# Top-2 expert choice: pairwise comparison of the logits instead of two searches over the gates

### What does this kernel compute?

```python
x1 = _layer_norm(x + attn_out, ln1_w, ln1_b)
gates = softmax(x1 @ gate_w.T + gate_b, axis=-1)          # 8 gates for each row
_, top_idx = top_k(gates, 2)                              # ties go to the earlier expert
top_gates = take_along_axis(gates, top_idx, axis=-1)
expert_outputs = einsum('bsd,efd->bsef', x1, expert_w) + expert_b
moe_out = sum(take_along_axis(expert_outputs, top_idx[..., None], axis=2) * top_gates[..., None], axis=2)
return _layer_norm(x1 + moe_out, ln2_w, ln2_b)
```

### What does the change do?

The two chosen experts of a row are found from its 8 logits `gl`: for each expert, the number of experts that stand ahead of it is counted with one 8 x 8 comparison per row (256 elements on each partition), a mask of the pairs whose second expert has the lower number, two sums and a subtraction, and compared with a constant for each expert. The shifted logits go to `ga`, where the exponential works in place, so that `gl` stays as it was. Only the last step, `pick3`, waits for the exponential; the division by the sum comes last. The estimates of the four turns in the scheduler change, and so do their dependences. One constant array `iota8` is replaced by two (`earlier8`, 64 columns, and `bars8`, 8 columns).

```diff
-              "pick0": ("DVE", 1.3, 0.1), "pick1": ("DVE", 1.4, 0.1), "pick2": ("DVE", 1.4, 0.1), "pick3": ("DVE", 1.0, 0.1),
+              "pick0": ("DVE", 0.8, 0.1), "pick1": ("DVE", 0.9, 0.1), "pick2": ("DVE", 0.3, 0.1), "pick3": ("DVE", 0.9, 0.1),
...
-        out[x("pick0")] = [x("exp"), last("e1", 2)]
-        for c in range(1, 4):
-            out[x(f"pick{c}")] = [x(f"pick{c - 1}")]
+        out[x("pick0")] = [x("gate"), last("e1", 2)]
+        out[x("pick1")] = [x("pick0")]
+        out[x("pick2")] = [x("pick1")]
+        out[x("pick3")] = [x("pick2"), x("exp")]
...
-                    act.activation(ga[:, :, :], gl[:, :, :], ACT.Exp).then_inc(gates_exp, 1)
+                    act.activation(ga[:, :, :], ga[:, :, :], ACT.Exp).then_inc(gates_exp, 1)
...
-                        tt(gl[:, :, :], gl[:, :, :], wide(gsum), ALU.subtract).then_inc(gates_shifted, 1)
+                        tt(ga[:, :, :], gl[:, :, :], wide(gsum), ALU.subtract).then_inc(gates_shifted, 1)
...
                 if c == 0:
+                    second = gl[:, :, :].unsqueeze(2).broadcast_to([P, TH, NE, NE])
+                    first = gl[:, :, :].unsqueeze(3).broadcast_to([P, TH, NE, NE])
+                    link(tt(ge[:, :, :, :], second, first, ALU.is_ge))
+                    pairs8 = earlier8[:, :].rearrange("p (e j) -> p e j", j=NE).unsqueeze(1).broadcast_to([P, TH, NE, NE])
+                    link(tt(ge[:, :, :, :], ge[:, :, :, :], pairs8, ALU.mult))
+                if c == 1:
+                    dve.tensor_reduce(gr[:, 0, :, :], ge[:, :, :, :], AX.X, ALU.add)
+                    link(dve.tensor_reduce(gr[:, 1, :, :], ge[:, :, :, :].rearrange("p t e j -> p t j e"), AX.X, ALU.add))
+                    link(tt(gr[:, 0, :, :], gr[:, 0, :, :], gr[:, 1, :, :], ALU.subtract))
+                if c == 2:
+                    link(tt(gmask[:, :, :], gr[:, 0, :, :], over_tiles(bars8, TH), ALU.is_lt))
+                if c == 3:
                     dve.wait_ge(gates_exp, n + 1)
                     link(dve.tensor_reduce(gsum[:, :], ga[:, :, :], AX.X, ALU.add))
                     link(dve.reciprocal(gsum[:, :], gsum[:, :]))
-                    link(tt(ga[:, :, :], ga[:, :, :], wide(gsum), ALU.mult))
-                    link(dve.tensor_copy(gb[:, :, :], ga[:, :, :]))
-                    link(dve.tensor_reduce(gsum[:, :], gb[:, :, :], AX.X, ALU.max))
-                if c in (1, 2):
-                    if c == 2:
-                        link(dve.tensor_reduce(gsum[:, :], gb[:, :, :], AX.X, ALU.max))
-                    link(tt(g[:, :, :], gb[:, :, :], wide(gsum), ALU.is_equal))
-                    link(tt(g[:, :, :], g[:, :, :], over_tiles(iota8, TH), ALU.mult))
-                    link(dve.tensor_reduce(gidx[:, :], g[:, :, :], AX.X, ALU.min))
-                    one = gmask if c == 1 else g
-                    link(tt(one[:, :, :], over_tiles(iota8, TH), wide(gidx), ALU.is_equal))
-                    if c == 1:
-                        link(dve.scalar_tensor_tensor(out=gb[:, :, :], in0=gmask[:, :, :], scalar=-2.0,
-                                                      in1=gb[:, :, :], op0=ALU.mult, op1=ALU.add))
-                if c == 3:
-                    link(tt(gmask[:, :, :], gmask[:, :, :], g[:, :, :], ALU.add))
-                    tt(g[:, :, :], ga[:, :, :], gmask[:, :, :], ALU.mult).then_inc(G_ready, 1)
+                    link(tt(gmask[:, :, :], ga[:, :, :], gmask[:, :, :], ALU.mult))
+                    tt(g[:, :, :], gmask[:, :, :], wide(gsum), ALU.mult).then_inc(G_ready, 1)
                     dve.wait_ge(G_ready, n + 1)
```

More of the change, by code:

```diff
@@ L626, in build @@
 def build(nc, x_d, wqkv_d, bqk_d, bv_d, wr_d, br_d, win_d, binqk_d, binv_d, wo_d, bo_d, wg_d, bg_d, we_d, be_d,
-          l1w_d, l1b_d, l2w_d, l2b_d, cos_d, sin_d, pairs_d, ident_d, seen_d, later_d, headsum_d, iota8_d, pick_rows_d, count_d, out_d):
+          l1w_d, l1b_d, l2w_d, l2b_d, cos_d, sin_d, pairs_d, ident_d, seen_d, later_d, headsum_d, earlier8_d, bars8_d, pick_rows_d, count_d, out_d):
     ctx = ExitStack()
@@ L675, in build @@
         sin = sb("sin", [P, T, HE // 2])
-        iota8 = sb("iota8", [P, NE])
+        earlier8 = sb("earlier8", [P, NE * NE])
+        bars8 = sb("bars8", [P, NE])
         qs = [sb(f"qs{i}", [P, HALF], F32R) for i in range(RING)]
@@ L753, in build @@
         ga = sb("ga", [P, TH, NE])
-        gb = sb("gb", [P, TH, NE])
+        gr = sb("gr", [P, 2, TH, NE])
+        ge = sb("ge", [P, TH, NE, NE])
         gmask = sb("gmask", [P, TH, NE])
-        gidx = sb("gidx", [P, TH])
         gsum = sb("gsum", [P, TH])
@@ L853, in build @@
         BROADCAST = [(binv, binv_d), (br, br_d), (bo, bo_d), (bg, bg_d), (l1w, l1w_d), (l1b, l1b_d),
-                     (l2w, l2w_d), (l2b, l2b_d), (iota8, iota8_d)]
+                     (l2w, l2w_d), (l2b, l2b_d), (earlier8, earlier8_d), (bars8, bars8_d)]
         n_first = len(FIRST)
@@ L2114, in host_arrays @@
         "headsum": (head[:, None] == np.arange(H)[None, :]).astype(np.float32),
-        "iota8": np.arange(NE, dtype=np.float32) - NE,
+        "earlier8": np.tril(np.ones((NE, NE), np.float32), -1).reshape(-1),
+        "bars8": np.arange(NE, dtype=np.float32) - (NE - 3),
         "pick_rows": (np.arange(P)[:, None, None] % ROWS // 2 == np.arange(NG)[None, :, None]).astype(np.float32).repeat(P, axis=2),
```

### What does the profiler show before the change?

One profiled execution on the slowest core, in us unless ns is written; L12 is line 12 of the kernel. 1 busy time (PEld: TensorE's weight loads), 2 busy tenths in 40 slices (PEclk: granted clock), 3 DMA queues, 4 the chain that ended last, 5 costly groups with the idle time before them and its releaser, 6 DMA issues. The chain is left out here.

```text
span 795.4 us, 15483 instructions
## 1 busy us (share of the span) xinstructions
PE 677.4 (85%) x5568; PEld 259.3 (33%) x5568; DVE 399.0 (50%) x1113; ACT 653.0 (82%) x738; POOL 324.4 (41%) x635
## 2 busy tenths in 40 slices
PE   5689979888899989988899879989997989899644
PEld 3333323333334333333233323333333323233322
DVE  6363453356445552555236643564534673552684
ACT  1599977899899988899799987999996898997441
POOL 3352235223733334234554444343572532434343
PEclk9699998999999997999999989999997999999885
DMA  7856276535666433424354525334553541320010
GB/s 194 272 193 225 71 237 237 140 108 200 209 206 229 146 108 106 127 81 139 117 204 146 170 98 147 99 109 154 171 173 109 162 146 55 84 80 2 0 40 28
DMA packets 76999, 109.84 MB, mean 138 GB/s; under 512 B 13784, under 2 KB 28256, under 8 KB 76896
## 3 DMA queue, kind: packets, MB, share of 16 engines
q1 hardware_dynamic: 72944, 107.32, 42.5%
q10 hardware_dynamic: 3952, 1.30, 0.7%
HBM read 60.91 MB, written 47.68 MB: 137 GB/s over the span
## 5 line engine op out<-in xcount | busy, mean ns | idle before, releaser
L1501 ACT ACTIVATE probs<-scores,shift 128x1024 f32<-128x1024 f32 x576 | 601.2, 1126 | 78.1 <-PE scores L1306 74.4
L1577 POOL TENSOR_SCALAR_AFFINE_SELECT probs<-probs 128x256 f32<-128x256 f32 (+1 forms) x448 | 199.7, 464 | 388.0 <-ACT probs L1501 387.6
L1331 PE MATMUL acc<-probs,v 128*9 128x512 f32 (+3 forms) x3072 | 321.2, 506 | 12.1 <-ACT num L1426 10.3
L1306 PE MATMUL scores<-qs,ks 32*128 32x512 f32 (+3 forms) x1536 | 184.9, 434 | 39.8 <-ACT probs L1501 36.8
L1306 PEld LDWEIGHTS scores<-qs,ks 32*128 32x128 f32 x1536 | 83.1, 189 | 252.3 <-ACT probs L1501 166.4
L1331 PEld LDWEIGHTS acc<-probs,v 128*9 128x9 f32 x3072 | 59.2, 101 | 134.3 <-issue 73.2
L1624 DVE TENSOR_TENSOR prod<-side,G 128x512 f32<-128x512 f32 x44 | 30.4, 691 | 95.4 <-PE side L1272 80.2
L1272 PE MATMUL side<-we,x1T 128*128 128x512 f32 x92 | 53.5, 664 | 3.7 <-DVE shift L1765 2.4
L1426 ACT ACTIVATE num<-acc 128x512 f32<-128x512 f32 x64 | 38.2, 596 | 7.8 <-PE acc L1331 7.7
L1558 POOL TENSOR_TENSOR moe<-psum 128x256 f32<-128x256 f32 x32 | 23.7, 742 | 39.0 <-DVE psum L1624 28.8
L1533 POOL TENSOR_TENSOR rstd<-rstd,expo 128x4 f32<-128x4 f32 x32 | 34.5, 1077 | 2.7
(11 more groups left out here) (189 smaller groups left out, 616.9 us busy)
## 6 DMA issues: line engine op xcount, KB each, us to landing
ks<-k_dram SPq DMA_DIRECT2D x96, 256.0 KB, 4.4
q_dram<-part SPq DMA_DIRECT2D x64, 256.0 KB, 3.2
qs<-q_dram SPq DMA_DIRECT2D x64, 256.0 KB, 3.2
num_dram<-num SPq DMA_DIRECT2D x60, 256.0 KB, 3.4
k_dram<-part SPq DMA_DIRECT2D x30, 256.0 KB, 3.8
xrow<-in_x SPq DMA_DIRECT2D x16, 256.0 KB, 4.3
nat<-num_dram SPq DMA_DIRECT2D x15, 256.0 KB
rdenb<-rden_dram SPq DMA_DIRECT2D x15, 256.0 KB
```

The costliest lines, as they stand in the source:

```text
L1306: ins = pe.matmul(dst, ks[u][r, kt // TH, (kt % TH) * P:(kt % TH + 1) * P], qs[u][r, q0:q0 + w], start=True, stop=not shifted)
L1331: ins = pe.matmul(acc[h * VW:h * VW + VC, q0:q0 + w], v9[V_OF[k]][:, kt, :, HG * hg + h], src, start=(s == 0), stop=last, skip_group_check ...
L1501: act.activation(dst, src, ACT.Exp, bias=shift[:, column(st):column(st) + 1], scale=SCALE).then_inc(probs_raw, 1)
L1577: ins = pool.affine_select(out=blocks, in_=blocks, compare_op=ALU.is_ge, fill=0.0, base=a - 1, pattern=[[0, blocks.shape[1]], [1, P]], cha ...
```

### What were the times without the change?

| | before |
|---|---|
| median of three runs, us | 794.54 |
| profiled execution, its own time, us | 797.25 |
| its span in the trace, us | 795.4 |
| mean granted TensorE clock, share of full | 0.941 |
| TensorE matmul busy, us | 677.4 (85%) |
| ScalarE busy, us | 653.0 (82%) |
| VectorE busy, us | 399.0 (50%), 1113 instructions |
| GpSimd busy, us | 324.4 (41%) |

### What did the forecast say?

ScalarE and TensorE were taken to bound the attention stream, most of the span. About 3 us counted off the last half gave 791.0 us, with up to 3 us more left open; range 787.0 to 795.5 us.

### Faster or slower?

The kernel now needs 0.62% less time.

The changed kernel took 789.42 us, the median of 17 runs (783.29 to 794.73), against 794.54 us before (17 runs in the same comparison, 789.62 to 797.97). The ratio is 0.9938, with a 95% interval of 0.9912 to 0.9964: about 5 us, or 0.6%, faster.

What follows compares the result with a forecast made beforehand.

Steps and rivals of the forecast that it cites:

- The cost of the instructions: Each pick: 17 short VectorE instructions become 10, about 3.0 us instead of 3.7, so 0.7 us a half.
- The start beside the exponential: Last half: six of ten pick instructions need no exponential and can run from 761.5 us; more gain than the 0.7 us.
- I count 3 us: Last half, behind the stream: G ready near 767 us instead of 770.17, some 3 us earlier, and what follows it too.
- Mostly hidden: Beside the attention stream: the picks' first seven uses run on VectorE mostly hidden; no gain was counted there.
- One or two microseconds either way: All along the stream: the scheduler's new estimates move jobs, expected to cost or save one or two microseconds.
- TensorE's clock: Last eight expert matmuls, 0.82 us each against 0.45 earlier: shorter TensorE idle time could take off up to 3 us, left open.

### Why was the prediction right in time and only partly in cause?

The main cause of the 5 us is the new pick on VectorE (the comparison of logits in place of two searches), and by the profiles most of it was gained beside the attention stream, not behind it: in the old order of turns the stream is 6.5 us shorter, the stretch behind it 0.7 to 2.0 us. With the comparison in the old order of turns (the scheduler's list as it was before the change) the kernel took 0.9919 of the time before (0.9890 to 0.9948), that is all of the gain of the whole change (0.9938, 0.9912 to 0.9964). With the comparison only in the six halves beside the stream the ratio was 0.9963 (0.9940 to 0.9985), with it only in the last two 0.9984 (0.9951 to 1.0017). The new order with the old searches gave 0.9969 (0.9939 to 0.9999); on top of the comparison it added nothing that could be measured. What is shown is that replacing the pick's code brings the gain. How much of it is fewer and other instructions, and how much is stops of VectorE that came out shorter with other code, is not: at both places where the gain can be seen such a stop is part of it, and no run moved the code without changing the pick.

**The time.** 791.0 us were predicted, with 787.0 to 795.5 as the range; 789.42 us came. That it would be faster, by less than 1%, was right. In part that is luck: the term for the last half was too large, the term beside the stream was put at nothing, and the two errors offset each other.

**The cost of the instructions.** The sum for a pick was four instructions of 256 elements at 0.43 us and six small ones, 3.0 us instead of 3.7. Measured over eight halves, the medians of the four are 0.43, 0.54, 0.41 and 0.62 us, the last being the sum that reads with a stride of 8 elements: 2.0 us instead of 1.7. The pick saves about 0.4 us by that sum, not 0.7; VectorE's busy time fell by 3.1 us over eight halves, 0.39 us each.

**The start beside the exponential.** The prediction made this the larger part: six of ten instructions can run before the exponential ends. In the trace the exponential of the last half ends at 758.98 us and the first instruction that needs it starts at 763.47 us, so nothing waits; but with the searches in the same order VectorE waited only 0.30 us for the exponential. In the last half the overlap itself is worth that little. Beside the stream, which the prediction did not look at, the searches in that order waited 1.2 to 3.5 us for the exponential in five halves, and the comparison in none; what that cost the stream was not measured apart. In the old order only one wait of 0.96 us goes. What held up the picks of the last half before, from 761.5 to 763.65 us, were other turns that stood ahead of them. From the start of the shift to the start of the last instruction of G the searches in the new order took 6.9 us and the comparison 5.9 us, and in the old order 8.1 us and 7.8 us (6.9 us from one kernel, the others alike in two or three).

**"I count 3 us" for the last half.** The prediction had the end come 3 us earlier because G, the weights of the experts, is ready 3 us earlier. This term was too large. In the old order the stretch behind the stream went from 58.4 to 56.4 us with the comparison everywhere, and to 57.7 us with it only in the last two halves; in the new order from 47.6 to 47.3 us. That is 0.1 to 2.0 us (with the two constants joined it was 47.5 us), and as the first two kernels run the same instructions there, 1.3 us of the 2.0 us can be chance.

**"Mostly hidden" beside the stream.** This is the step that failed. The prediction took the first seven uses of the pick as mostly free because ScalarE and TensorE bound the stream on the average. (In the kernel before only six ran there; the seventh began at 739.74 us, behind the stream.) In the old order the stream between the 24th and the 64th copy took 439.4 us on the mean of three kernels with the searches and 432.9 us on the mean of two with the comparison. Two of the 40 passes (a pass is the stretch from one copy of `num` to the next) divide the kernels with the searches from those with the comparison, and they hold 3.8 of the 6.5 us. In one the traces show the way: the third half's picks stood on VectorE ahead of the copy of the next stretch's shift, and TensorE waited 2.4 us for it. With 2.2 us less between the two (1.0 us of it fewer pick instructions at that place, 1.4 us a stop of VectorE inside the search, less 0.2 us of other work), the wait was gone and the pass took 7.6 and 9.7 us instead of 9.9 to 11.3. TensorE's granted clock was 0.50 of full, the lower of its two levels, in the 4 us behind that wait, but it fell without the wait too (0.72 over 12 us with the wait, 0.86 and 0.72 without), so the clock is not shown to be the comparison's gain. The second place is a pass without picks, which took 9.5 and 10.7 us instead of 11.7 to 11.8 us. TensorE waited 3.1 and 3.2 us there for a copy of VectorE instead of 4.1 to 4.3 us, since a stop of VectorE was 1 us shorter (3.5 instead of 4.4 to 4.6 us); why it was shorter is open.

**"One or two microseconds either way" for the order.** Each half of it was far larger. In the profiled executions the new order shortens the stretch behind the stream by 9 to 11 us and lengthens the stream by 8 to 12 us from the 24th copy on: the seventh half's pick and four expert jobs were moved, not saved. The net of these sums is 2.3 us of gain with the searches and 2.7 us of loss with the comparison, the same way as the timed runs but within their intervals. That the net was small was foreseen; that it is the difference of two large numbers was not.

**TensorE's clock.** A part of up to 3 us was left open for the last expert matmuls at the higher clock. They still took 0.82 us each, so nothing of it came, although TensorE waited only 1.51 us for G. It stood idle again right after, for 3.78 us, until the bias job could run (4.72 us before), and its granted clock was 0.54 from 768 to 772 us, 1.00 in the 4 us before.

What stays open: how the 5 us of the whole change divide between the comparison and the order is known only within the intervals, some 2 to 3 us. The cost of the additional constant, 4 us in the profile, was not shown: with one more load in the kernel before the ratio was 0.9994 (0.9963 to 1.0025).

### What carries over to other kernels?

An engine that is busy half of the time and off the critical path on the average can still be on it at the changes of stage, where it works in order through a backlog ahead of the one small result that the next stage needs: look at what stands ahead of that result before calling work hidden. A change to the estimates of a scheduler is a second change; time the new code in the old order and the old code in the new order before giving the credit to either. And where two executions of one design differ by several microseconds, compare them stage by stage and with more than one kernel of each kind: stages in which both run the same instructions show how much is chance.

### What did the runs show of the hardware?

VectorE stops for 3.0 to 4.7 us at eight places of the kernel before, with "issue" as the only reason. All eight follow the branch over a block that is not run, at the start of a stretch. This is the branch ahead of the stop in pass 40, from the kernel before:

```profile
L2069 DVEq COMPARE_BRANCH  x1: 63/63/63, 466.9 to 466.9; - x1
```

The next VectorE instruction starts at 470.00 us, 3.1 us after it; at the other seven it is 2.8 to 4.0 us. The queue that carries instructions moved two packets between 467.8 and 468.0 us:

```profile
q14 instruction: 2, 0.02, 27.9%
```

Behind the eight branches its first packet comes 0.4 to 1.8 us later. The Trainium skill, "Runtime: NRT & Kernel Launch", section "Instruction fetch mechanics", says that a taken branch to a page of code outside the current window has to fetch that page by DMA before the engine goes on. The trace agrees in the place of the stops and in these packets; no run here changed the code's layout alone. Ten such branches run in that execution. Behind the other two, at 29.9 and 551.7 us, VectorE is idle as well (7.7 and 4.5 us), but the idle time ends with a load of `x` and with TensorE, so a stop cannot be told from those waits.

Before any pick runs, the same instructions of the stream (only the constants loaded at the start differ) took 260.1 to 265.9 us from the first exponential to the 24th copy in eight executions, in steps that sit at few places (passes 2, 9 and 13 above all); most passes repeat to 0.1 us. In the kernel before the granted clock is low at two of them: 0.50 from 120 to 124 us, in pass 9, and 0.63 from 148 to 152 us, in pass 13. Between executions of one kernel the time varies by 6 to 17 us, with a mean granted clock between 0.927 and 0.957 over all of them, and that is what limits every comparison above.
